# Rows laid out contiguously for the loads, the first logits chunk by chunk, and K'x four steps behind

## The chip, the cores and the metric

One Trainium2 chip runs the program on 8 cores. Each core takes one batch element, with its own copies of all weights, and no core talks to another. The metric is the device time of the slowest core in microseconds (us). On a core, TensorE (PE) multiplies, VectorE (DVE), ScalarE (ACT) and GpSimd (POOL) work beside it, and 16 DMA engines move data. Loads that turn f32 in memory into bf16 on chip are issued from POOL's queue; SyncE (SP) issues loads and stores of f32.

## The reference

Batch 8, N = 4096 rows, D = 1024. A linear attention with a full-width context, then a gated feed-forward layer; each is followed by an addition and a layer norm.

```
q   = softmax(x Wq, over the 1024 features)
k   = softmax(x Wk, over the 4096 rows)
ctx = (k^T (x Wv)) * 0.125            # 1024 x 1024
x1  = layernorm(x + (q ctx / 1024) Wo + bo)
xr, xk = mixes of x1 and of x1 shifted by one row
out = layernorm(x1 + sigmoid(xr Wr) * (relu(xk Wk')^2 Wv'))
```

## The kernel before

**Algebra.** k^T (x Wv) Wo is computed as (k^T x)(Wv Wo). So the first stage makes G = K'x, where K' is the unnormalised softmax of the keys with a running maximum; P = Wv Wo is made in between; then M = G P, and later q M.

**Tiling.** Rows of x come in 8 windows of T = 512 (`NW`), the 1024 key columns in 8 chunks of 128 (`NCH`). A step s is one window and one chunk, `w, c = s // 8, s % 8`; there are NS = 64. For a step PE does
- `k_step(s)`: 8 matmuls of 128x512, logits of the chunk, contracted over the 8 row groups of Wk (L338);
- `k_transpose(s)`: 4 transposes of the exponentials `kx` (L349), which `k_evict` (ACT, L624) copies to `kn`;
- `g_step(s)`: 8 matmuls of 128x512 of `kn` with the rows `xn` of x (L366), which `g_add` (DVE, L804 and L806) adds to `g_acc`.

Between them `k_max` (DVE, L786 to L792) takes the maximum and `k_exp` (ACT, L614) the exponential. `kn` has two buffers, `kx` eight. PSUM has 8 banks: 0 and 1 hold logits, 2 and 3 transposes, 4 to 7 products of `g_step` and of `p_product`.

**Order.** It is written out by hand for each engine. Window 0 is special: `k_first` (L324) takes the 8 contraction groups one after another as they arrive and fills all 8 banks, one per chunk, so no chunk's logits are complete before the last group has landed. Then transposes and `g_step` 0 to 7 follow, without `k_step` in between. From s = 8 on each round is k_step(s), k_transpose(s-1), g_step(s-2). At s = `P_STEP` = 32, PE makes the 128 matmuls of `p_product` (L381), whose 16 results ACT copies out (`p_evict`, L630). After the last step the queries follow (`q_tile`, L443); DVE in the meantime sums, inverts and scales (L817, L819, L957, L959, `g_scale` L823).

**Loads.** POOL's queue is first come, first served: eight pairs of a row group of `xT` (128 rows of 2 KB f32, written as 1 KB) and of Wk (128 rows of 4 KB, written as 2 KB), then `xn` of window 0, `xt` of window 1, `xn` of window 1. Each later `xt` waits for a count of finished `k_step` (`kmm`), each later `xn` for finished `g_step` (`gmm`); the 2 MB weight loads stand between them (`wavT` and `wo` behind `xn` of window 2, and `xt` of window 3 behind those). SP's first loads (`mur`, `muk`, `bo_b`) wait for 16 finished `k_step`.

Of the kernel before, what the change touches and what calls it, by code (L numbers as in the profile page):

```python
# [26 lines left out]
def build_nc():  # L27
# [5 lines left out]
    xT_h = dram_in("xT", [D, N])  # L33
    x_h = dram_in("x", [N, D])
    wq_h = dram_in("wq", [D, D])
    wk_h = dram_in("wk", [D, D])
    wavT_h = dram_in("wavT", [D, D])
    wo_h = dram_in("wo", [D, D])
    wrT_h = dram_in("wrT", [D, D])
    wkT_h = dram_in("wkT", [D, D])  # L40
    wvT_h = dram_in("wvT", [D, D])
# [566 lines left out]
    def scalar_program(e):  # L608
        def k_exp(s):
# [116 lines left out]
        for s in range(8):  # L726
            k_exp(s)
        for s in range(8):
            k_evict(s)
        for s in range(8, NS + 1):  # L730
# [359 lines left out]
```

## Time and profile before

| | us |
|---|---|
| three runs of the kernel before, median (lowest) | 947.39 (947.2) |
| the profiled execution | 948.62 |
| its slowest core, first to last instruction | 947.0 |
| the eight cores' spans | 943.5 to 947.0 |
| mean granted TensorE clock, all cores | 0.989 to 0.991 |
| PE busy on the slowest core | 900.2 |
| DVE, ACT, POOL busy | 596.8, 406.2, 60.4 |

In the views below, `[idle before <-releaser]` is how long the engine stood still before the row and what ended it. PEclk is the granted TensorE clock in parts of 2.4 GHz. DMA sizes are those written, in bf16 for POOL's loads; twice as much is read. "To landing" runs from the issue to the last byte.

### The profile page before, as it was taken

To read this page: it belongs to the slowest core of one execution; us is meant where nothing else is said; L and a number is where in the kernel's file an instruction comes from. 1 tells how busy PE (TensorE), PEld (TensorE's weight loads), DVE (VectorE), ACT (ScalarE), POOL (GpSimd) and SP (SyncE) were. 2 spreads that over 40 slices of the span, in tenths; PEclk is the share of its full clock that TensorE was granted. 3 is DMA by queue.
4 is the path that set the end of the run, shared out by engine and by line. 5 is a ranking of instruction groups with operands and counts; after the bars stand their busy time and mean duration, and the time that the engine had idled before them with its cause. 6 is when DMAs were issued, how large, how long until landed. Compare 5 with 4: busy or idle time off the path is not lost.

```text
span 947.0 us, 14293 instructions; the slowest of 8 cores (943.5 to 947.0 us)
## 1 busy us (share of the span) xinstructions
PE 900.2 (95%) x4672; PEld 437.4 (46%) x4672; DVE 596.8 (63%) x1004; ACT 406.2 (43%) x857; POOL 60.4 (6%) x94
## 2 busy tenths in 40 slices
PE   4699999999999997899999999999999999999995
PEld 1244444444444544445445445545544544544442
DVE  0366660466665366857677668677767768786754
ACT  0333433344435404545616526435444454526442
POOL 5010010010000000000100100100000000010000
PEclk9799999999999999999999999999999999999998
DMA  9969999289321621100430340150070061002022
GB/s 122 151 95 158 135 139 158 47 137 158 62 45 55 169 89 23 23 1 1 109 114 1 58 165 1 26 197 1 1 223 1 1 173 51 1 1 90 1 89 90
DMA packets 39880, 74.86 MB, mean 79 GB/s; under 512 B 3840, under 2 KB 20224, under 8 KB 39808
## 3 DMA queue, kind: packets, MB, share of 16 engines
q0 software_dynamic: 28368, 39.85, 28.4%
q1 hardware_dynamic: 11440, 34.09, 10.0%
q8 instruction: 40, 0.66, 0.3%
q14 instruction: 32, 0.26, 0.1%
HBM read 97.00 MB, written 16.78 MB: 120 GB/s over the span
## 4 chain that ended last, share of the span: by engine, by line
PE 86%; DVE 5%; issue 3%; DMA 2%; ACT 2%; POOL 1%; ACTq 0%; DVEq 0%; POOLq 0%
PE pd L366 12%; PE pd L443 11%; PE pd L513 11%; PE pd L483 10%; PE pd L338 10%; PE pd L547 10%; PE pd L534 10%; PE pd L415 3%; PE pd L381 3%; PE pd L499 3%; DMA wk_sb<-wk 2%; DVE xw L887 2%; PE pd L349 2%; PE pd L458 1%; DVE bs L868 1%
## 5 line engine op out<-in xcount | busy, mean ns | idle before, releaser
L366 PE MATMUL pd<-xn,kn 128*128 128x512 bf16 x512 | 123.4, 385 | 4.2 <-ACT kn L624 4.2
L547 PE MATMUL pd<-wv_sb,ka 128*128 128x512 bf16 x512 | 121.0, 379 | 0.0
L534 PE MATMUL pd<-wr_sb,xr 128*128 128x512 bf16 x512 | 120.9, 379 | 0.0
L483 PE MATMUL pd<-m_sb,qT 128*128 128x512 bf16 x512 | 112.9, 379 | 2.8 <-DVE xw L861 1.8
L443 PE MATMUL pd<-wq_sb,xq 128*128 128x512 bf16 x512 | 114.4, 379 | 1.0 <-DVE xw L861 1.0
L513 PE MATMUL pd<-xk,wk_sb 128*128 128x512 bf16 x512 | 112.8, 379 | 1.8 <-DVE xk L900 1.8
L338 PE MATMUL pd<-xt,wk_sb 128*128 128x512 bf16 x448 | 105.7, 379 | 0.0
L723 ACT ACTIVATE th<-pd 128x512 f32<-128x512 f32 x64 | 38.4, 601 | 130.8 <-PE pd L534 130.4
L806 DVE SCALAR_TENSOR_TENSOR g_acc<-g_acc,al,pd 128x512 f32<-128x512 f32 x112 | 83.5, 747 | 14.7 <-PE pd L366 1.7
L789 DVE TENSOR_REDUCE nmt<-pd 128x1 f32<-128x512 f32 x56 | 38.7, 692 | 80.4 <-PE pd L338 80.4
L624 ACT ACTIVATE kn<-pd 128x512 bf16<-128x512 bf16 x64 | 38.1, 598 | 112.6 <-PE pd L349 112.6
L483 PEld LDWEIGHTS pd<-m_sb,qT 128*128 128x128 bf16 x512 | 49.9, 98 | 61.8 <-issue 3.7
L547 PEld LDWEIGHTS pd<-wv_sb,ka 128*128 128x128 bf16 x512 | 50.1, 98 | 60.5 <-issue 0.5
L513 PEld LDWEIGHTS pd<-xk,wk_sb 128*128 128x128 bf16 x512 | 49.4, 98 | 60.0 <-issue 2.3
L443 PEld LDWEIGHTS pd<-wq_sb,xq 128*128 128x128 bf16 x512 | 49.4, 98 | 56.5 <-issue 1.5
L658 ACT ACTIVATE qn<-pd,nmx 128x1024 bf16<-128x1024 f32 x32 | 35.6, 1113 | 90.5 <-DVE nmx L841 90.3
L534 PEld LDWEIGHTS pd<-wr_sb,xr 128*128 128x128 bf16 x512 | 50.1, 98 | 50.7
L366 PEld LDWEIGHTS pd<-xn,kn 128*128 128x128 bf16 x512 | 48.1, 99 | 52.0 <-issue 7.4
L338 PEld LDWEIGHTS pd<-xt,wk_sb 128*128 128x128 bf16 x448 | 43.8, 98 | 52.6
L861 DVE SCALAR_TENSOR_TENSOR xw<-pd,rq,xw 128x512 f32<-128x512 f32 x64 | 47.6, 745 | 29.4 <-PE pd L483 29.1
L918 DVE SCALAR_TENSOR_TENSOR th<-th,pd 128x512 f32<-128x512 f32 x64 | 43.9, 685 | 32.4 <-PE pd L547 32.3
L898 DVE SCALAR_TENSOR_TENSOR xr<-pd,mur_sb,hr 128x512 bf16<-128x512 f32 x64 | 47.9, 749 | 22.3 <-ACT hk L697 22.3
(82 smaller groups left out, 1035.0 us busy)
## 6 DMA issues: line engine op xcount, KB each, us to landing
xw<-x SPq DMA_DIRECT2D x32, 512.0 KB, 7.0
out<-xw SPq DMA_DIRECT2D x32, 512.0 KB, 3.1
xn<-x POOLq DMA_DIRECT2D x8, 1024.0 KB, 11.5
xq<-xT POOLq DMA_DIRECT2D x8, 1024.0 KB, 9.9
xt<-xT POOLq DMA_DIRECT2D x7, 1024.0 KB, 22.0
wk_sb<-wk POOLq DMA_DIRECT2D x8, 256.0 KB, 14.6
wavT_sb<-wavT POOLq DMA_DIRECT2D x1, 2048.0 KB, 24.5
wo_sb<-wo POOLq DMA_DIRECT2D x1, 2048.0 KB, 37.0
```

The costliest lines, as they stand in the source:

```text
L338: m = e.matmul(bank(k_bank(s)), wk[:, i * D + 128 * c:i * D + 128 * (c + 1)], xt[w % 2][:, i * T:(i + 1) * T], start=(i == 0), stop=(i == 7))
L366: m = e.matmul(bank(4 + 2 * (s % 2) + h), kn[s % 2][:, t * 128:(t + 1) * 128], xn[w % 2][:, t * D + 512 * h:t * D + 512 * (h + 1)], start= ...
L443: m = e.matmul(bank(b + h), xq[:, i * T + 128 * t:i * T + 128 * (t + 1)], wq[:, i * D + 512 * h:i * D + 512 * (h + 1)], start=(i == 0), st ...
L483: m = e.matmul(bank(2 + h), qT[:, d * T + 128 * t:d * T + 128 * (t + 1)], m_sb[:, d * D + 512 * h:d * D + 512 * (h + 1)], start=(d == 0), ...
L513: i = e.matmul(bank(m % 2), wk2[:, k * D + 128 * m:k * D + 128 * (m + 1)], xk[:, k * T:(k + 1) * T], start=(k == 0), stop=(k == 7))
L534: m = e.matmul(bank(4 + j % 2), xr[w % 2][:, k * T + 128 * t:k * T + 128 * (t + 1)], wr[:, k * D + 512 * h:k * D + 512 * (h + 1)], start=( ...
L547: m = e.matmul(bank(6 + j % 2), ka[:, k * T + 128 * t:k * T + 128 * (t + 1)], wv2[:, k * D + 512 * h:k * D + 512 * (h + 1)], start=(k == 0 ...
L789: e.tensor_reduce(nmt[:, s % 2:s % 2 + 1], bank(k_bank(s)), AX.X, ALU.max, negate=True).then_inc(vmx, 1)
L806: e.scalar_tensor_tensor(g, g, al[w % 2][:, c:c + 1], b, ALU.mult, ALU.add).then_inc(gac, 1)
L861: e.scalar_tensor_tensor(xs, bank(2 + h), rq[w % 2][:, t:t + 1], xs, ALU.mult, ALU.add).then_inc(uev, 1)
L898: e.scalar_tensor_tensor(xr[w % 2][:, c * T:(c + 1) * T], h, mur[:, c:c + 1], hr[c % 2][:, 0:T], ALU.mult, ALU.add)
L918: e.scalar_tensor_tensor(th[j % 4][:], th[j % 4][:], 1.0, bank(6 + j % 2), ALU.add, ALU.mult).then_inc(zt, 1)
```

## The change

Five edits, all of the first stage and of its loads.

1. All inputs and weights are laid out in memory by the host so that each load reads one contiguous piece per partition. A window of `xT` or `x` and a whole weight become 128 rows of 16 KB or 32 KB instead of 512 or 1024 rows of 2 KB or 4 KB. Wk is blocked by output chunk.
2. The first loads are four pieces of `xt` with two row groups each (`l_first`), and eight pieces of Wk, one per chunk (`l_wk`). Their order is: xt piece 0, Wk 0, xt pieces 1 to 3, Wk 1 to 3, `xn` of window 0, Wk 4 to 7, `xt` of window 1.
3. `k_first` goes. Window 0 uses `k_step` like the others, with banks 0 and 1.
4. `g_step` runs four steps behind `k_step` (`LAG`), and stands ahead of it in a round. `kn` has eight buffers. The loop runs to NS + 4.
5. The waits around `p_product` and the order of `g_add`, `k_max`, `k_exp` and `k_evict` follow.

```diff
-        for i in range(8):
-            e.dma_start(out=xt[0][:, i * T:(i + 1) * T], in_=xT_h[i * 128:(i + 1) * 128, 0:T]
-                        ).then_inc(l_first[i], 16)
-            e.dma_start(out=wk[:, i * D:(i + 1) * D], in_=wk_h[i * 128:(i + 1) * 128, :]
-                        ).then_inc(l_first[i], 16)
+        load_first(0)
+        load_wk(0)
+        for i in range(1, 4):
+            load_first(i)
+        for c in range(1, 4):
+            load_wk(c)
         load_xn(0)
+        for c in range(4, 8):
+            load_wk(c)
         load_xt(1)
...
         def k_step(s):
             w, c = s // 8, s % 8
-            if c == 0:
+            if w == 0:
+                e.wait_ge(l_wk[c], 16)
+            elif c == 0:
                 e.wait_ge(l_xt[w % 2], xt_loaded(w))
-            if s < 10:
-                e.wait_ge(tev, s - 1)
-            else:
+            if s >= 2:
                 e.wait_ge(kex, s - 1)
             for i in range(8):
-                m = e.matmul(bank(k_bank(s)), wk[:, i * D + 128 * c:i * D + 128 * (c + 1)],
+                if s == 0 and i % 2 == 0:
+                    e.wait_ge(l_first[i // 2], 16)
+                m = e.matmul(bank(s % 2), wk[:, c * D + 128 * i:c * D + 128 * (i + 1)],
                              xt[w % 2][:, i * T:(i + 1) * T], start=(i == 0), stop=(i == 7))
...
-            if s in (P_STEP - 2, P_STEP - 1):
-                e.wait_ge(pev, 14 if s == P_STEP - 2 else 16)
+            if s in (P_STEP - LAG, P_STEP - LAG + 1):
+                e.wait_ge(pev, 16)
             elif s >= 2:
                 e.wait_ge(gac, 2 * (s - 1))
...
-        k_first()
-        k_transpose(0)
-        for s in range(8):
-            if s < 7:
-                k_transpose(s + 1)
-            g_step(s)
-        for s in range(8, NS + 2):
+        for s in range(NS + LAG):
             if s == P_STEP:
                 p_product()
+            if s >= LAG:
+                g_step(s - LAG)
             if s < NS:
                 k_step(s)
-            if 9 <= s <= NS:
+            if 1 <= s <= NS:
                 k_transpose(s - 1)
-            if s >= 10:
-                g_step(s - 2)
...
-        for s in range(8, NS + 2):
+        for s in range(NS + LAG):
+            if s >= LAG:
+                g_add(s - LAG)
             if s < NS:
                 k_max(s)
-            if s >= 10:
-                g_add(s - 2)
```

**Place 1, PE, the first window.** Before, at the end of `k_first` (kx_59 and kx_60 are the first two buffers of `kx`, kn_67 the first of `kn`):

```order
L324 MATMUL pd<-xt_56,wk_sb 128x512 [waits l_first7]
L324 MATMUL pd<-xt_56,wk_sb 128x512 x7
L349 MATMUL pd<-id_b,kx_59 128x128 [waits ini,kex]
L349 MATMUL pd<-id_b,kx_59 128x128 x3
L349 MATMUL pd<-id_b,kx_60 128x128 [waits kex]
L349 MATMUL pd<-id_b,kx_60 128x128 x3
L366 MATMUL pd<-xn_53,kn_67 128x512 [waits l_xn0,tev,kex]
L366 MATMUL pd<-xn_53,kn_67 128x512 x7
```

Now, from `k_step(3)` on (L331 is `k_step`, L342 `k_transpose`, L357 `g_step`):

```order
L331 MATMUL pd<-xt_56,wk_sb 128x512 [waits l_wkc3,kex]
L331 MATMUL pd<-xt_56,wk_sb 128x512 x7
L342 MATMUL pd<-id_b,kx_61 128x128 [waits kex,tev]
L342 MATMUL pd<-id_b,kx_61 128x128 x3
L357 MATMUL pd<-xn_53,kn_67 128x512 [waits l_xn0,tev]
L357 MATMUL pd<-xn_53,kn_67 128x512 x7
L331 MATMUL pd<-xt_56,wk_sb 128x512 [waits l_wkc4,kex]
L331 MATMUL pd<-xt_56,wk_sb 128x512 x7
L342 MATMUL pd<-id_b,kx_62 128x128 [waits kex,tev]
L342 MATMUL pd<-id_b,kx_62 128x128 x3
```

The first `g_step` stood behind all 64 matmuls of window 0's logits; now it stands behind 32 of them, and the other 32 stand behind it.

**Place 2, PE, the end of `p_product`.** Before (L381):

```order
L381 MATMUL pd<-wo_sb,wavT_sb 128x512 [waits pev]
L381 MATMUL pd<-wo_sb,wavT_sb 128x512 x7
L338 MATMUL pd<-xt_56,wk_sb 128x512 [waits l_xt0,kex]
L338 MATMUL pd<-xt_56,wk_sb 128x512 x7
L349 MATMUL pd<-id_b,kx_66 128x128 [waits kex,tev]
L349 MATMUL pd<-id_b,kx_66 128x128 x3
L366 MATMUL pd<-xn_54,kn_67 128x512 [waits tev,pev]
```

Now (L372):

```order
L372 MATMUL pd<-wo_sb,wavT_sb 128x512 [waits pev]
L372 MATMUL pd<-wo_sb,wavT_sb 128x512 x7
L357 MATMUL pd<-xn_54,kn_71 128x512 [waits tev,pev]
L357 MATMUL pd<-xn_54,kn_71 128x512 x7
L331 MATMUL pd<-xt_56,wk_sb 128x512 [waits l_xt0,kex]
L331 MATMUL pd<-xt_56,wk_sb 128x512 x7
```

The `g_step` that waits for ACT's copies (`pev`) moved ahead of `k_step(32)`.

**Place 3, DVE, the end of the first stage.** Before, from `g_add(61)` on:

```order
L806 SCALAR_TENSOR_TENSOR g_acc<-g_acc,al_100,pd 128x512 [waits alp,gmm]
L806 SCALAR_TENSOR_TENSOR g_acc<-g_acc,al_100,pd 128x512 [waits gmm]
L806 SCALAR_TENSOR_TENSOR g_acc<-g_acc,al_100,pd 128x512 [waits alp,gmm]
L806 SCALAR_TENSOR_TENSOR g_acc<-g_acc,al_100,pd 128x512 [waits gmm]
L817 TENSOR_TENSOR sacc<-sacc,al_100 128x8 [waits kex,alp,vsa]
L819 TENSOR_TENSOR sacc<-sacc,sw_102 128x8 [waits vsa]
L957 RECIPROCAL sinv<-sacc 128x8 [waits vsa]
L959 TENSOR_SCALAR sinv<-sinv 128x8 [waits vsa]
L823 TENSOR_SCALAR gs<-g_acc,sinv 128x1024 [waits siv,kmm,gac]
L823 TENSOR_SCALAR gs<-g_acc,sinv 128x1024 [waits gac]
L806 SCALAR_TENSOR_TENSOR g_acc<-g_acc,al_100,pd 128x512 [waits alp,gmm]
L806 SCALAR_TENSOR_TENSOR g_acc<-g_acc,al_100,pd 128x512 [waits gmm]
```

Now, from `g_add(60)` on:

```order
L787 SCALAR_TENSOR_TENSOR g_acc<-g_acc,al_106,pd 128x512 [waits alp,gmm]
L787 SCALAR_TENSOR_TENSOR g_acc<-g_acc,al_106,pd 128x512 [waits gmm]
L798 TENSOR_TENSOR sacc<-sacc,al_106 128x8 [waits kex,alp,vsa]
L800 TENSOR_TENSOR sacc<-sacc,sw_108 128x8 [waits vsa]
L934 RECIPROCAL sinv<-sacc 128x8 [waits vsa]
L936 TENSOR_SCALAR sinv<-sinv 128x8 [waits vsa]
L804 TENSOR_SCALAR gs<-g_acc,sinv 128x1024 [waits siv,kmm,gac]
L804 TENSOR_SCALAR gs<-g_acc,sinv 128x1024 [waits gac]
L787 SCALAR_TENSOR_TENSOR g_acc<-g_acc,al_106,pd 128x512 [waits alp,gmm]
L787 SCALAR_TENSOR_TENSOR g_acc<-g_acc,al_106,pd 128x512 [waits gmm]
L787 SCALAR_TENSOR_TENSOR g_acc<-g_acc,al_106,pd 128x512 [waits alp,gmm]
L787 SCALAR_TENSOR_TENSOR g_acc<-g_acc,al_106,pd 128x512 [waits gmm]
```

One `g_add` stood behind the sums and two scalings; now three do (61, 62 and, next, 63).

## Rows read from the trace of the kernel before

**Rows 1.** Page: busy time of the engines.
```profile
PE 900.2 (95%) x4672; PEld 437.4 (46%) x4672; DVE 596.8 (63%) x1004; ACT 406.2 (43%) x857; POOL 60.4 (6%) x94
```

**Rows 2.** Who waited for whom: engine line waited for, us, times, longest.
```profile
PE pd L324 <- DMA wk_sb<-wk: 15.2, 5, 8.3
...
PE pd L366 <- ACT kn L624: 4.2, 1, 4.2
```

**Rows 3.** Timeline of the head: start us, us, engine, line, operation.
```profile
8.26 3.57 PE L324 MATMUL pd<-xt,wk_sb 128*128 128x512 bf16 x8 [8.26 <-DMA wk_sb<-wk]
...
9.59 0.66 POOL L252 DMA_DIRECT2D wk_sb<-wk  x1
10.11 0.89 POOL L241 DMA_DIRECT2D xn<-x  x1
...
40.30 3.57 PE L366 MATMUL pd<-xn,kn 128*128 128x512 bf16 x8 [4.22 <-ACT kn L624]
```

**Rows 4.** Timeline of PE, a full round of the loop.
```profile
66.63 1.89 PE L338 MATMUL pd<-xt,wk_sb 128*128 128x512 bf16 x8
...
68.58 1.89 PE L366 MATMUL pd<-xn,kn 128*128 128x512 bf16 x8
...
70.31 1.89 PE L338 MATMUL pd<-xt,wk_sb 128*128 128x512 bf16 x8
```

**Rows 5.** Stretches: busy per engine, PEclk, DMA share, GB/s.
```profile
0.00:31.40 31.40, 16.34 (x56) 5.76 (x56) 0.00 (x0) 0.00 (x0) 12.20 (x28) 0.95 0.96 130
...
36.60:45.80 9.20, 5.50 (x16) 2.24 (x17) 1.70 (x3) 4.53 (x13) 0.00 (x0) 0.50 1.10 156
45.80:51.70 5.90, 5.90 (x37) 3.03 (x36) 4.11 (x6) 1.57 (x3) 0.00 (x0) 0.96 1.02 120
```

**Rows 6.** DMA issues of the head: KB each, us to landing.
```profile
wk_sb<-wk POOLq DMA_DIRECT2D x1, 256.0 KB, 21.8
...
xn<-x POOLq DMA_DIRECT2D x1, 1024.0 KB, 26.5
```

**Rows 7.** DMA queue in 258:270 (xT's rows alone), then in 71:84 (weights alone).
```profile
q0 software_dynamic: 1040, 1.05, 58.2%
...
q0 software_dynamic: 1018, 2.05, 105.2%
```

**Rows 8.** Page: DMA queues: packets, MB, share of 16 engines.
```profile
q0 software_dynamic: 28368, 39.85, 28.4%
...
q8 instruction: 40, 0.66, 0.3%
```

**Rows 9.** Timeline of POOL, and landing of those loads.
```profile
59.06 0.75 POOL L241 DMA_DIRECT2D xn<-x  x1 [24.20 <-PE pd L366]
...
83.77 0.88 POOL L236 DMA_DIRECT2D xt<-xT  x1 [22.20 <-PE pd L338]
...
xt<-xT POOLq DMA_DIRECT2D x1, 1024.0 KB, 23.6
```

**Rows 10.** Timeline at the end of p_product, PE and ACT.
```profile
171.47 1.89 PE L338 MATMUL pd<-xt,wk_sb 128*128 128x512 bf16 x8
171.73 0.60 ACT L630 ACTIVATE p_sb<-pd 128x512 bf16<-128x512 f32 x1 [1.13 <-PE pd L381]
```

**Rows 11.** Timeline of PE at the end of the first stage.
```profile
285.45 1.89 PE L338 MATMUL pd<-xt,wk_sb 128*128 128x512 bf16 x8
...
289.57 0.38 PE L349 MATMUL pd<-id_b,kx 128*128 128x128 bf16 x4 [0.29 <-ACT kx L614]
289.81 3.61 PE L366 MATMUL pd<-xn,kn 128*128 128x512 bf16 x16
```

**Rows 12.** Timeline of DVE there.
```profile
288.53 1.61 DVE L806 SCALAR_TENSOR_TENSOR g_acc<-g_acc,al,pd 128x512 f32<-128x512 f32 x2
290.94 1.61 DVE L806 SCALAR_TENSOR_TENSOR g_acc<-g_acc,al,pd 128x512 f32<-128x512 f32 x2 [0.80 <-PE pd L366]
...
295.05 1.40 DVE L806 SCALAR_TENSOR_TENSOR g_acc<-g_acc,al,pd 128x512 f32<-128x512 f32 x2
```

More of the change, by code:

```diff
@@ L31, in dram_in @@
         return nc.dram_tensor(name, shape, F32, kind="ExternalInput").ap()
[L33 to L41, printed above, removed]
+    xT_h = dram_in("xT", [NW, 128, 8 * T])
+    x_h = dram_in("x", [NW, 128, NT * D])
+    wk_h = dram_in("wk", [128, 8 * D])
+    wq_h = dram_in("wq", [128, 8 * D])
+    wavT_h = dram_in("wavT", [128, 8 * D])
+    wo_h = dram_in("wo", [128, 8 * D])
+    wrT_h = dram_in("wrT", [128, 8 * D])
+    wkT_h = dram_in("wkT", [128, 8 * D])
+    wvT_h = dram_in("wvT", [128, 8 * D])
     bo_h = dram_in("bo", [D])
@@ L75, in build_nc @@
     kx = [bf(f"kx{i}", 176 + i, T) for i in range(8)]
-    kn = [bf(f"kn{i}", 184 + i, T) for i in range(2)]
+    kn = [bf(f"kn{i}", 184 + i, T) for i in range(8)]
     xw = [f32(f"xw{i}", [96, 112, 80][i], NT * D) for i in range(3)]
@@ L145, in build_nc @@
     l_xt = [sem("l_xt0"), sem("l_xt1")]
-    l_first = [sem(f"l_first{i}") for i in range(8)]
+    l_first = [sem(f"l_first{i}") for i in range(4)]
+    l_wk = [sem(f"l_wkc{i}") for i in range(8)]
     l_xn = [sem("l_xn0"), sem("l_xn1")]
@@ L375, in p_product @@
                 r, h = q // 2, q % 2
-                if q < 4:
-                    e.wait_ge(gac, 2 * (P_STEP - 3) if q < 2 else 2 * (P_STEP - 2))
-                else:
+                if q == 0:
+                    e.wait_ge(gac, 2 * (P_STEP - LAG))
+                elif q >= 4:
                     e.wait_ge(pev, q - 3)
@@ L621, in k_evict @@
             e.wait_ge(tmm, s + 1)
-            if s >= 2:
-                e.wait_ge(gmm, 2 * (s - 1))
-            e.activation(kn[s % 2][:], bank_bf(t_bank(s))[:, 0:T], ACT.Copy, bias=0.0,
+            if s >= 8:
+                e.wait_ge(gmm, 2 * (s - 7))
+            e.activation(kn[s % 8][:], bank_bf(2 + s % 2)[:, 0:T], ACT.Copy, bias=0.0,
                          scale=1.0).then_inc(tev, 1)
@@ L724, in r_tanh @@
                          scale=0.5).then_inc(thv, 1)
[L726 to L730, printed above, removed]
+        for s in range(NS + 1):
             if s == P_STEP:
                 p_evict()
-            if s >= 9:
+            if s >= 1:
                 k_evict(s - 1)
@@ L941, in z_stats @@
                 e.tensor_scalar(ve2[w % 2][:, r], m[:, r, 1], EPS, None, ALU.add).then_inc(vv2, 1)
-        for s in range(8):
-            k_max(s)
-        for s in range(8):
-            g_add(s)
-        for s in range(8, NS + 2):
+        for s in range(NS + LAG):
+            if s >= LAG:
+                g_add(s - LAG)
             if s < NS:
                 k_max(s)
-            if s >= 10:
-                g_add(s - 2)
             if s % 8 == 1 and 9 <= s < NS:
@@ L1066, with rows @@
     nc = _NC_CACHE
+    def rows(a):
+        a = np.asarray(a, np.float32)
+        return np.ascontiguousarray(a.reshape(8, 128, D).transpose(1, 0, 2)).reshape(128, 8 * D)
     base = {
[L1068 to L1074 removed]
+        "wq": rows(L0_attn_Wq),
+        "wk": np.ascontiguousarray(np.asarray(L0_attn_Wk, np.float32).reshape(8, 128, 8, 128)
+                                   .transpose(1, 2, 0, 3)).reshape(128, 8 * D),
+        "wavT": rows(np.asarray(L0_attn_Wv).T),
+        "wo": rows(L0_attn_Wo),
+        "wrT": rows(np.asarray(L0_ffn_W_r).T),
+        "wkT": rows(np.asarray(L0_ffn_W_k).T),
+        "wvT": rows(np.asarray(L0_ffn_W_v).T),
         "bo": np.ascontiguousarray(np.asarray(L0_attn_bo, np.float32)),
```

61 lines of the change are left out of this document (21 added, 40 removed).

## The prediction

> **What bounds the kernel now.** I read the page's busy times first. PE is busy 900.2 of 947.0 us [rows 1], so an edit pays only where it takes PE's idle or slow time away, or PE's work; the change leaves PE the same matmuls. Next, who waited for whom: PE's only long wait is for Wk's pieces at the start, 15.2 us, and 4.2 us for the first copy of `kn` [rows 2]. The timeline shows the head: the first matmul at 8.26, the last piece of Wk issued at 9.59, the first `g_step` at 40.30 [rows 3]. That piece landed 21.8 us after its issue, at 31.4; `xn` of window 0, issued at 10.11, at 36.6 [rows 3, 6]. Last, a round of the loop: `k_step` at 66.63, `g_step` at 68.58, next `k_step` at 70.31 [rows 4]. A round is 3.68 us: 1.73 (70.31 - 68.58) for `g_step`, as much for `k_step` with its 8 like matmuls, 0.22 for the transposes. PE stands still nowhere in it. So all that can be won lies ahead of 66.63, which is `k_step(11)`.
>
> **How the new head runs.** Everything hangs on when `xn` of window 0 has landed; call that Y. Ahead of it come 2 MB (written size) of xt and Wk 0 to 3, as PE needs them: `k_step` 0 to 3 (6.9 us of matmuls) run as pieces arrive and end before Y, at no cost. The order of PE shows `g_step(0)` as the next thing behind `k_step(3)` and its neighbours, waiting for `l_xn0`. After Y, PE owes four rounds for s = 4 to 7, three for s = 8 to 10, and `g_step(7)`, before `k_step(11)`: 7 x 3.68 + 1.73 = 27.5 us.
>
> PE will have stood still before Y, so its clock is low again. Before, it was granted 0.50 in 36.6 to 45.8, after PE had stood still 4.22 us, and 0.96 in 45.8 to 51.7 [rows 3, 5]. From 40.30 to 45.8 plus 8% of the next 5.9 us (0.04 missing of a drop of 0.5) is 6.0 us at half speed, so 3.0 us lost. I take the same loss; if the pieces come so evenly that the clock holds, it is 0.
>
> So `k_step(11)` starts at Y + 30.5. Before it now stand `g_step` 0 to 7, where there were 0 to 8; one `g_step`, 1.73, is still owed and is paid at the end. The gain of the head is 66.63 - 1.73 - 30.5 - Y = 34.4 - Y.
>
> **Y.** It is the mark of 3 MB (3.15 million bytes) on the queue. Before, the third MB landed at 31.4 with Wk's last piece: upper bound. But by 31.4 the engines had moved 130 GB/s x 31.4 = 4.08 million bytes [rows 5]; by bytes the mark is 3.15 / 0.130 = 24.2. The 7.2 us between are a lag: a load lands when the slowest of 16 engines is through, while the others work ahead on `xn`. Lower bound 24.2. What the longer rows do to this is open, as no load here reads 16 KB rows. Those with 1 KB and 2 KB rows (written) differ little when alone: 58.2% of 12 us for 1.05, which is 7.0 us, and 105.2% of 13 us for 2.05, 7.0 us for the same 1.05 [rows 7]. So I count no gain in pace, but a third of the lag, because fewer and larger pieces lie ahead of `xn` and it is issued sooner: Y = 24.2 + 2/3 x 7.2 = 29.0. Head: 34.4 - 29.0 = +5.4 us.
>
> The Trainium skill (DMA: Bandwidth & Descriptors, Specifications) puts the smallest transfer at line rate at 512 B. By that rule all rows of before are long enough already and the new layout gives nothing; the pair of rows of this trace agrees with it, 7.0 us beside 7.0.
>
> Is `xt` of window 1 in time for `k_step(8)`? PE comes to it at Y + 4 x 3.68 + 1.73 + 3.0 = Y + 19.5. Behind `xn` come 2 MB, 14.0 us at 7.0. In time, with 5.5 us to spare, so the new bound here is PE. Wk 4 is 1.8 us behind `xn`, under the slow `g_step(0)`.
>
> **Place 2, the end of `p_product`.** `g_step(28)` now waits for the sixteenth copy. Before, PE went on at 171.47 while ACT copied until 172.33 [rows 10]. It will start about 0.2 after that, at 172.55: 1.1 us lost. All of PE stands behind it.
>
> **Place 3, the end of the stage.** DVE's sums and two scalings took from the end of one pair of adds, 292.55, to the next at 295.05: 2.5 us [rows 12]. Now `g_add(60)` goes ahead of them. On the old axis it ends at 290.14, so `g_add(61)` starts at 292.65 and ends, at 1.40, at 294.05. `g_step(63)` waits for it. Without the wait it would start after `g_step` 61 and 62, at 289.81 + 2 x 1.73 = 293.27 [rows 11]. With 0.1 for the signal that is 0.9 us lost. The first query tile stands behind it, with all that follows. `g_add(62)` and (63) end some 3 us after that; `q_transpose(0, 0)`, which waits for them, stands behind 32 more matmuls, 6.9 us. The deferred `g_step` was counted above.
>
> **The loads of window 3.** `xt` of window 3 landed at 83.77 + 23.6 = 107.4, and `k_step(24)` wanted it at 66.63 + 13 x 3.68 = 114.5: 7.1 us of cover [rows 4, 9]. The chain ahead of it (`xn` of window 2, `wavT`, `wo`) started at 59.06, when `g_step(7)` was done [rows 9], and took 48.3 us to this landing. Now `g_step(7)` ends at `k_step(11)`'s start, 59.5, so the landing is at 107.8, and `k_step(24)` comes at 59.5 + 47.8 = 107.3. The cover is gone: 0.5 us lost, up to 2.5 if SP's small loads, now issued 7 us sooner, take more of it. Later windows have no 4 MB of weights ahead of an `xt` with so little time; `xn` of window 3 is wanted 14 us later still.
>
> **Nothing else.** Eight `kn` buffers relax a wait that PE did not feel in the loop. `g_add` and `k_max` change places on DVE, but of a round's 3.68 us its two adds take only 1.61 [rows 12]. From the queries on, orders are the same and x's rows for them land under PE's work. Building the addresses of 14 loads instead of 18 happens beside landing data.
>
> **The sum.** 5.4 - 1.1 - 0.9 - 0.5 = 2.9 us. The profiled execution's 948.62 becomes 945.7; I set the change against the median of the runs, 947.39, which the profile exceeds by 1.2: **944.5**.
>
> **The rivals.**
>
> *The lag goes with the small pieces.* If sixteen engines keep step once their work is eight equal rows each, Y is near 24.2 and the head gives 10.2 us; with `k_step(24)`'s wait unchanged or gone the sum is 7.7 to 8.2: 939.4. For it: 4.08 million bytes had been moved when 3.15 had landed. Against: the lag was there with 2 KB rows too. A Y below 24.2 needs a better pace than any row shows.
>
> *The layout and the order give nothing.* Y = 31.4, head +3.0, and 2.5 are lost at the other places: 946.9; with the wait at `k_step(24)` at its 2.5, 948.9.
>
> *Slower: long rows are handled badly.* The only long pieces in the trace are instruction fetches, 40 of 16 KB at 0.3% of 16 x 947 us, 1.1 us each; POOL's loads need 28.4% of it for 28368 packets, 0.15 us for 1.4 KB written, so 2.8 KB read [rows 8]. Reading 16 KB costs 0.87 by the second and 1.1 by the first, 1.3 times as much. Then the chain to window 3 takes 48.3 x 1.3 = 62.8 us, `k_step(24)` waits 15 us, and Y moves by 2 us: 947.4 - 2.9 + 14.5 + 2 = 961. It decides from a chain of 51 us on, where the wait eats the 2.9. Slower by over 2% (966.4) needs 1.45 times.
>
> **How the numbers follow.** Y between 27 and 31 with a small wait at window 3, 942.5 to 946.5: 0.50. Lag gone, 939 to 942.5: 0.17, and below it 0.04. Nothing or a little slower, 946.5 to 949: 0.21. Slower through late loads, above 949: 0.08. The range 938.5 to 949 leaves out 0.12. 2% is 19 us, about what a measurement of this kernel can tell from no change; the head's idle and slow time that could be won is less than that. Faster by over 2%: 0.01; slower by over 2%: 0.02; within: 0.97.
>
> **What would show it.** In the changed profile: PE's wait for `xn` before the first `g_step`, ending near 29; PEclk 0.5 after it; `k_step(11)` near 59.5; a wait of PE of about 1 us for `p_sb`'s last copy and for `g_acc` before the last `g_step`; PE waiting 0 to 2.5 us for `xt` near 107; rounds of 3.68 elsewhere, and the span from the first query matmul to the end as before. I am wrong if Y lies outside 24 to 31.4, if the clock stays up before Y, or if a wait for a load turns up in the loop.

## The result and the profile after

The changed kernel takes 941.36 us (median, 940.32 to 942.3) beside 947.4 of the kernel before in the same series: ratio 0.9934, 95% interval [0.9914, 0.9953]. That is 6.0 us faster, within the 2%, and about twice the 2.9 us of the forecast (944.5; range 938.5 to 949). Five more runs in a later series (e5 below) gave 0.9928 [0.9915, 0.994]. The profiled execution took 940.41, its slowest core (core 3) 938.8; all eight lie between 937.1 and 938.8. Against 947.0 before, that is 8.2 us; the other 2.2 us lie in where the two profiled executions stand to their medians (1.2 above, 1.0 below). In some executions half of the chip runs at a lower clock and takes longer; these are left out, which leaves e10 below without a ratio.

Busy times, then the DMA queues with packets, MB and share of 16 engines (page of the changed kernel):

```profile
PE 897.2 (96%) x4672; PEld 436.5 (47%) x4672; DVE 597.1 (64%) x1004; ACT 407.7 (43%) x857; POOL 49.2 (5%) x90
...
q0 software_dynamic: 5904, 39.85, 25.5%
```

Against [rows 1, 8]: the same matmuls, PE 3.0 us less busy with them since fewer ran at half speed; the same bytes on POOL's queue in 5904 packets instead of 28368, in 25.5% of the engines' time instead of 28.4%. Both shares are of the slowest core; on the eight cores they are 25.4 to 26.9% and 28.3 to 31.6%.

PE's waits of the changed kernel (line waited for, us, times, longest):

```profile
PE pd L331 <- DMA wk_sb<-wk: 10.5, 2, 9.6
...
PE pd L331 <- DMA xt<-xT: 3.0, 3, 1.6
...
PE pd L357 <- DMA xn<-x: 1.7, 1, 1.7
...
PE pd L357 <- ACT p_sb L615: 0.8, 1, 0.8
PE pd L357 <- DVE g_acc L787: 0.8, 1, 0.8
```

The 15.2 and 4.2 us of [rows 2] have become 10.5, 3.0 and 1.7, and the two small waits at places 2 and 3 are there.

Its head (timeline of PE; the third row is `g_step(0)`, the fourth `k_step(4)`, the fifth `k_step(11)`, then `k_step(13)` and `(14)`):

```profile
9.62 1.01 PE L331 MATMUL pd<-xt,wk_sb 128*128 128x512 bf16 x2 [9.62 <-DMA wk_sb<-wk]
...
17.52 3.57 PE L331 MATMUL pd<-xt,wk_sb 128*128 128x512 bf16 x8 [0.85 <-DMA wk_sb<-wk]
...
27.52 1.89 PE L357 MATMUL pd<-xn,kn 128*128 128x512 bf16 x8 [1.69 <-DMA xn<-x]
29.24 1.89 PE L331 MATMUL pd<-xt,wk_sb 128*128 128x512 bf16 x8
...
54.98 1.89 PE L331 MATMUL pd<-xt,wk_sb 128*128 128x512 bf16 x8
...
62.33 1.89 PE L331 MATMUL pd<-xt,wk_sb 128*128 128x512 bf16 x8
...
66.01 1.89 PE L331 MATMUL pd<-xt,wk_sb 128*128 128x512 bf16 x8
```

`k_step(1)` (17.52) still runs at half speed; before `g_step(0)` PE stood still 1.69 us, and its 8 matmuls took 1.89, full speed. `k_step(11)` follows 27.46 us after. Rounds are 3.68 (66.01 - 62.33).

The stretches of [rows 5], same columns, in the changed kernel:

```profile
0.00:31.40 31.40, 16.23 (x65) 6.12 (x66) 4.31 (x7) 5.95 (x12) 9.25 (x24) 1.00 0.94 137
36.60:45.80 9.20, 9.20 (x52) 4.49 (x51) 4.93 (x8) 2.70 (x6) 0.53 (x1) 1.00 0.78 133
```

137 GB/s instead of 130 at the start, and a granted clock of 1.00 where it was 0.50. The first row takes in `g_step(0)`, also at 1.00. How fast PE was is surer read from its matmuls: in 17.50:21.00 the view gives 1.00 as well, and `k_step(1)` there took 3.57 us for 8.

POOL's issues that answer to [rows 9], and the landing of the second:

```profile
55.68 0.53 POOL L236 DMA_DIRECT2D xn<-x  x1 [12.45 <-PE pd L357]
...
72.12 0.53 POOL L233 DMA_DIRECT2D xt<-xT  x1 [14.85 <-PE pd L331]
```
```profile
xt<-xT POOLq DMA_DIRECT2D x1, 1024.0 KB, 27.2
```

`xt` of window 3 landed at 72.1 + 27.2 = 99.3, 43.6 us after the issue of `xn` of window 2; before it was 48.3. PE came to `k_step(24)` at 102.8 without a wait.

The ends of `p_product` and of the stage ([rows 10, 11]), PE:

```profile
159.09 1.89 PE L357 MATMUL pd<-xn,kn 128*128 128x512 bf16 x8 [0.84 <-ACT p_sb L615]
...
279.15 3.61 PE L357 MATMUL pd<-xn,kn 128*128 128x512 bf16 x16
283.54 1.89 PE L357 MATMUL pd<-xn,kn 128*128 128x512 bf16 x8 [0.77 <-DVE g_acc L787]
```

The account: head 66.63 - 1.73 - 54.98 = 9.9 us won, 0.8 and 0.8 lost, 8.3 in all; the spans say 8.2. So nothing else of size moved.

### The profile page after: what moved, and what is told of

Same layout as the page of the kernel before. It is cut to its first block, busy times and chain, and to the rows that moved or that the text cites. A ratio compares the mean times of both kernels' runs of the same rounds, so it can differ in the third digit from the quotient of the medians.

```text
span 938.8 us, 14288 instructions; the slowest of 8 cores (937.1 to 938.8 us)
## 1 busy us (share of the span) xinstructions
PE 897.2 (96%) x4672; PEld 436.5 (47%) x4672; DVE 597.1 (64%) x1004; ACT 407.7 (43%) x857; POOL 49.2 (5%) x90
## 3 DMA queue, kind: packets, MB, share of 16 engines
q0 software_dynamic: 5904, 39.85, 25.5%
## 4 chain that ended last, share of the span: by engine, by line
PE 87%; DVE 5%; issue 3%; DMA 2%; ACT 1%; POOL 1%; ACTq 0%; DVEq 0%; POOLq 0%
PE pd L357 11%; PE pd L434 11%; PE pd L331 11%; PE pd L504 11%; PE pd L474 11%; PE pd L538 10%; PE pd L525 10%; PE pd L406 3%; PE pd L372 3%; PE pd L490 3%; DMA xn<-x 2%; DVE xw L868 2%; PE pd L342 1%; PE pd L449 1%; DVE bs L849 1%
## 5 line engine op out<-in xcount | busy, mean ns | idle before, releaser
L331 PE MATMUL pd<-xt,wk_sb 128*128 128x512 bf16 x512 | 125.1, 387 | 13.5 <-DMA wk_sb<-wk 10.5
L357 PE MATMUL pd<-xn,kn 128*128 128x512 bf16 x512 | 120.8, 379 | 3.3 <-DMA xn<-x 1.7
L787 DVE SCALAR_TENSOR_TENSOR g_acc<-g_acc,al,pd 128x512 f32<-128x512 f32 x112 | 82.7, 747 | 40.4 <-PE pd L357 29.2
L331 PEld LDWEIGHTS pd<-xt,wk_sb 128*128 128x128 bf16 x512 | 50.2, 99 | 76.8 <-issue 19.0
L357 PEld LDWEIGHTS pd<-xn,kn 128*128 128x128 bf16 x512 | 47.3, 98 | 49.9 <-issue 4.4
L899 DVE SCALAR_TENSOR_TENSOR th<-th,pd 128x512 f32<-128x512 f32 x64 | 43.8, 684 | 32.6 <-PE pd L538 32.5
## 6 DMA issues: line engine op xcount, KB each, us to landing
xn<-x POOLq DMA_DIRECT2D x8, 1024.0 KB, 10.5
```

The lines of the kernel that those rows point to most:

```text
L331: m = e.matmul(bank(s % 2), wk[:, c * D + 128 * i:c * D + 128 * (i + 1)], xt[w % 2][:, i * T:(i + 1) * T], start=(i == 0), stop=(i == 7))
L357: m = e.matmul(bank(4 + 2 * (s % 2) + h), kn[s % 8][:, t * 128:(t + 1) * 128], xn[w % 2][:, t * D + 512 * h:t * D + 512 * (h + 1)], start= ...
L787: e.scalar_tensor_tensor(g, g, al[w % 2][:, c:c + 1], b, ALU.mult, ALU.add).then_inc(gac, 1)
L899: e.scalar_tensor_tensor(th[j % 4][:], th[j % 4][:], 1.0, bank(6 + j % 2), ALU.add, ALU.mult).then_inc(zt, 1)
```

## The experiments

e1 to e4 ran together on a chip where the kernel before takes 955.59 us; e5 to e8 and e9 to e12 where it takes 947.62 and 947.79, as in the forecast. So ratios are compared across the first group and the others, times only within one.

**e1 and e2: the layout alone, the order alone.** e1 is the kernel before with the new layout:

```diff
-            e.dma_start(out=xt[w % 2][:].rearrange("p (c n) -> p c n", c=8),
-                        in_=xT_h.rearrange("(c p) n -> p c n", p=128)[:, :, T * w:T * (w + 1)]
-                        ).then_inc(l_xt[w % 2], 16)
+            e.dma_start(out=xt[w % 2][:], in_=xT_h[w]).then_inc(l_xt[w % 2], 16)
```

(and so for all loads); e2 is the changed kernel with these lines the other way round, so with rows as before in all but Wk.

> The kernel before with the contiguous layout alone; loads of the head in the old order and sizes. Theory: both parts matter; the layout alone lets the 3 MB mark land earlier than 31.4 by the saving of fewer pieces per load, 1 to 3 us, and the head stays the old one, so the time falls by that: ratio to before 0.997 to 0.999. Rival (the layout gives the whole gain of the head): the mark falls to about 27.5 and the ratio to 0.994 to 0.996. Rival (the layout gives nothing): 31.4 and a ratio of 1.000.

> The changed kernel with x, xT and all weights but Wk laid out as before (rows of 2 and 4 KB read); order, sizes of the head's loads and LAG as changed. Theory: xn of window 0 lands 1 to 3 us later than the 27.5 of the changed kernel, and the 4 MB of weights ahead of xt of window 3 take 48 us instead of 43.6, so that it lands near 105 and k_step(24), wanted at about 104 to 105, waits 0 to 3 us; time 3 to 5 us above the changed kernel, ratio to before 0.996 to 0.999. Rival (order alone does it): landing near 27.5, no wait at k_step(24), ratio 0.993.

e1: 950.68 us, ratio 0.9945 [0.9922, 0.9968]. e2: 952.76, ratio 0.9949 [0.9928, 0.997]. PE in e1, `g_step(0)` and `k_step(11)`:

```profile
37.17 3.57 PE L359 MATMUL pd<-xn,kn 128*128 128x512 bf16 x8 [4.22 <-ACT kn L617]
...
63.27 1.89 PE L331 MATMUL pd<-xt,wk_sb 128*128 128x512 bf16 x8
```

With nothing but longer rows the head of the slowest core came 3.1 to 3.4 us sooner than in [rows 3, 4] (40.30 and 66.63); the 4.22 us and the slow matmuls stayed. The two profiles are of different series: over the eight cores `g_step(0)` starts at 37.1 to 38.4 in e1, at 38.0 to 40.4 in the kernel before, 2.5 us apart by the medians. The span of e1's slowest core is 948.7 all the same, since its mean granted clock from 400 to 900 us was 0.99; on core 4, where it was 1.00, the span is 942.8. In e2, `xt` of window 3 came late; PE at `k_step(24)`, then POOL's issues of the chain and the landing:

```profile
110.41 3.57 PE L339 MATMUL pd<-xt,wk_sb 128*128 128x512 bf16 x8 [5.18 <-DMA xt<-xT]
```
```profile
57.97 0.75 POOL L238 DMA_DIRECT2D xn<-x  x1 [12.10 <-PE pd L365]
...
74.41 0.88 POOL L233 DMA_DIRECT2D xt<-xT  x1 [13.92 <-PE pd L339]
```
```profile
xt<-xT POOLq DMA_DIRECT2D x1, 1024.0 KB, 35.8
```

The chain took 74.4 + 35.8 - 58.0 = 52.2 us instead of 43.6, and PE paid 5.18, with 8 matmuls at half speed (3.57) behind it. Five of the eight cores waited there, 3.1 to 5.2 us. So each half of the change makes the kernel faster alone, and the order with short rows does run into the wait that the forecast named.

**e3: two steps behind.** `LAG = 2` in the changed kernel.

> The changed kernel with g_step two steps behind instead of four. PE then stops for xn of window 0 behind k_step(1) instead of k_step(3). Theory: two k_steps and two transposes (3.9 us) that ran ahead of the landing at 27.5 now run behind it, PE stands still from about 21.5 to 27.5, long enough that its clock falls, 3 us more; of that two g_steps less are owed at the end, but they are the same work. So the span is 5 to 7 us longer than the changed kernel's 938.8: ratio to before 0.999 to 1.001. Rival (the lag only loosens waits in the loop): 0 to 1 us longer.

1020.82 us, ratio 1.0672 [1.0646, 1.0699]: 65 us slower than the kernel before, far above what was expected. PE's waits, then two rounds:

```profile
PE pd L357 <- ACT kn L609: 61.9, 62, 1.1
```
```profile
62.30 1.89 PE L357 MATMUL pd<-xn,kn 128*128 128x512 bf16 x8 [0.98 <-ACT kn L609]
64.03 1.89 PE L331 MATMUL pd<-xt,wk_sb 128*128 128x512 bf16 x8
65.75 0.39 PE L342 MATMUL pd<-id_b,kx 128*128 128x128 bf16 x4
67.14 1.89 PE L357 MATMUL pd<-xn,kn 128*128 128x512 bf16 x8 [1.00 <-ACT kn L609]
```

Rounds of 4.84 (67.14 - 62.30). In the kernel before two steps were enough because `k_step` stood between a transpose and the `g_step` that reads its copy. Edit 4 put `g_step` first in the round; with two steps it now asks for the copy of the transposes issued right before it. The larger distance is not only for the head: it pays for the new place of `g_step`.

**e4: `xn` behind all of Wk.** `load_xn(0)` stands behind `load_wk` 4 to 7.

> The changed kernel with xn of window 0 loaded behind all eight pieces of Wk. It lands at the 4 MB mark, near 33.4 instead of 27.5. PE stands still from 25.8 to 33.4. Theory (the clock falls when PE stands still that long, and it did not in the changed kernel because it stood still only 1.7 us): granted clock 0.5 for about 6 us behind the landing, k_step(11) at 33.4 + 27.5 + 3.0 = 63.9, span 8.9 us above the changed kernel's. Rival (no such loss): k_step(11) at 60.9, span 5.9 us above.

953.7 us, ratio 0.9982 [0.9964, 1.0001]. `g_step(0)`, `k_step(4)`, `k_step(11)`:

```profile
34.23 2.29 PE L357 MATMUL pd<-xn,kn 128*128 128x512 bf16 x5 [8.29 <-DMA xn<-x]
...
37.58 1.89 PE L331 MATMUL pd<-xt,wk_sb 128*128 128x512 bf16 x8
...
63.32 1.67 PE L331 MATMUL pd<-xt,wk_sb 128*128 128x512 bf16 x7
```

The landing of `xn` sets the head, as the forecast had it: 34.23 + 27.46 + 1.6 for a `g_step(0)` of 3.35 us (37.58 - 34.23) at half speed instead of 1.73. On the eight cores the loss was 1.5 to 2.8 us, always after at least 6.5 us of standing still. With the layout alone the ratio was 0.9945 (e1), so the new order gains only with `xn` ahead of the second half of Wk.

**e5: the changed kernel again,** as the base of e6 to e8.

> The changed kernel once more, on the same chip as the next three, as their base. On record stands its ratio 0.9934 to the kernel before. Theory: the account of the two traces (8.1 us, of which 9.9 is won at the head, 1.0 lost at the end of p_product, 0.8 before the last g_step) holds on every chip, so the ratio is 0.991 to 0.994, and in the trace g_step(0) starts between 26 and 28.5 with less than 2.5 us of waiting ahead of it. Rival: the head differs with the chip's DMA by some us; then the ratio comes out at 0.995 to 0.998 with g_step(0) near 30.

940.72 us, ratio 0.9928 [0.9915, 0.994]. Its slowest core:

```profile
25.81 3.50 PE L357 MATMUL pd<-xn,kn 128*128 128x512 bf16 x8 [1.97 <-DMA xn<-x]
29.10 2.01 PE L331 MATMUL pd<-xt,wk_sb 128*128 128x512 bf16 x8
...
54.96 1.89 PE L331 MATMUL pd<-xt,wk_sb 128*128 128x512 bf16 x8
```

Here the clock did fall: `xn` was 1.7 us earlier than on the slowest core of the first profile, and `k_step(11)` came at the same time, 29.15 after `g_step(0)`. Six of the eight cores lost nothing (27.46), one 0.4. So the clock's part is 0 to 1.7 us by core and execution.

**e6: the two small waits taken out.**

```diff
-            if s >= LAG:
+            if s >= LAG and s != P_STEP:
                 g_step(s - LAG)
             if s < NS:
                 k_step(s)
             if 1 <= s <= NS:
                 k_transpose(s - 1)
+            if s == P_STEP:
+                g_step(s - LAG)
```

DVE likewise, and `g_scale` 1, 3 and 5 behind the last `g_add`.

> The changed kernel with two orders moved. At s = 32, g_step(28) and g_add(28) stand behind k_step(32) and k_max(32) instead of ahead of them, so that k_step(32), which needs nothing of P, covers ACT's last copy. At the end of the stage, g_scale(1), (3) and (5) stand behind the last g_adds. The work is the same. Theory: the two waits of PE in the changed kernel, 0.84 us for p_sb's last copy and 0.77 us for g_acc, are real losses that the new order brought; both vanish and the kernel is 1.6 us shorter than e5: ratio to e5 0.9983. Rival A: the scalings that I put behind the adds are now late for the products that read them, or q_max is late behind them; the wait returns as one for another buffer in the first query tiles, and the gain is 0.8 us or less. Rival B: nothing, 0 us, because the first query tiles stand behind something else than PE's order.

939.15 us, ratio 0.9912 [0.9899, 0.9926]; against e5 1.6 us, as expected. PE behind `p_product`, and at the end of the stage:

```profile
159.22 1.89 PE L331 MATMUL pd<-xt,wk_sb 128*128 128x512 bf16 x8
...
279.28 5.34 PE L357 MATMUL pd<-xn,kn 128*128 128x512 bf16 x24
284.46 7.07 PE L434 MATMUL pd<-wq_sb,xq 128*128 128x512 bf16 x32
```

Both waits are gone and none took their place.

**e7: PE kept at work.** To e4 come 30 matmuls ahead of `g_step(0)`:

```diff
+            if s == 0:
+                e.wait_ge(tev, 1)
+                for _ in range(30):
+                    e.matmul(bank(7), kn[0][:, 0:128], xt[0][:, 0:T], start=True, stop=True)
```

> e4_xn_late with 30 more matmuls of 128x512 that nobody reads (on kn and xt, into bank 7, which holds nothing yet), put between the first transposes of k_step(3) and g_step(0), where PE stood still for 8.29 us in e4. Full speed makes them 6.5 us, half speed 13. Same loads, same wait for xn (g_step(0) started at 34.23 there). Theory: the clock falls because PE stands still; with this work it stays at 1.00, g_step(0) takes 1.9 us for its 8 matmuls instead of 3.4, and k_step(11) starts at the landing of xn + 27.5 instead of + 29.1: 1.6 us less than e4, ratio to the kernel before 0.9965 beside e4's 0.9982. Rival: the clock has not fully risen there for another reason than the idle time; the matmuls of g_step(0) are as slow as in e4 and the time is that of e4 or longer.

946.75 us, ratio 0.9993 [0.9984, 1.0003], not to be told from e4's. The slowest core, then core 0:

```profile
25.14 6.64 PE L351 MATMUL pd<-xt,kn 128*128 128x512 bf16 x30
34.34 3.51 PE L361 MATMUL pd<-xn,kn 128*128 128x512 bf16 x8 [2.56 <-DMA xn<-x]
```
```profile
32.10 1.89 PE L361 MATMUL pd<-xn,kn 128*128 128x512 bf16 x8 [1.46 <-DMA xn<-x]
33.83 1.89 PE L331 MATMUL pd<-xt,wk_sb 128*128 128x512 bf16 x8
```

On six cores the clock held, behind gaps of 0.3 to 1.6 us, where in e4 all eight lost: standing still is the cause. But on the two cores whose `xn` came last (34.34 and 33.66) the 30 matmuls ended 2.6 and 2.5 us too soon and the clock fell. One of them is the slowest core, and it makes the time of this execution (948.84, the longest of eleven). In seven of the eleven no core took over 945.4, so there the clock may have held on all, and still 945.97 to 947.03 us are no better than e4 by the ratios. e4 was not run on this chip; what the held clock is worth in time stays open. As a remedy it didn't reach every core; as a test of the cause it holds.

**e8: three steps behind.** `LAG = 3`.

> The changed kernel with LAG = 3 instead of 4. In e3, with 2, each round took 4.83 us instead of 3.68, because g_step stands ahead of k_step and waits for the copy of the transposes that PE issued just before. Theory: with 3 a whole k_step (1.73 us) stands between those transposes and the g_step, more than the 1.0 us of waiting seen in e3 with 2; rounds are 3.68 again, and only the head changes: k_step(3) stands behind g_step(0), PE stands still 1.7 us longer before xn's landing, perhaps with a fallen clock for 1.6 us more. One g_step fewer is owed at the end, so the total is 0 to 3.4 us longer than e5: k_step(3) moves behind the landing (+1.73), and the clock (0 to +1.6). Ratio to e5 1.000 to 1.0036. Rival: 3 is not enough either for PE's waits on exp and copies, rounds of more than 3.75 us turn up, and the kernel is over 4 us longer than e5.

942.67 us, ratio 0.995 [0.9938, 0.9963], to e5 1.0022: inside what was expected. The slowest core, `g_step(0)`, `k_step(3)`, then `k_step(11)` and `k_step(12)`; below them `g_step(0)` on core 0:

```profile
27.60 3.57 PE L357 MATMUL pd<-xn,kn 128*128 128x512 bf16 x8 [4.83 <-DMA xn<-x]
30.97 3.16 PE L331 MATMUL pd<-xt,wk_sb 128*128 128x512 bf16 x8
...
61.65 1.89 PE L331 MATMUL pd<-xt,wk_sb 128*128 128x512 bf16 x8
...
65.32 1.89 PE L331 MATMUL pd<-xt,wk_sb 128*128 128x512 bf16 x8
```
```profile
26.53 1.89 PE L357 MATMUL pd<-xn,kn 128*128 128x512 bf16 x8 [3.10 <-DMA xn<-x]
```

Rounds are 3.67 again, so three steps carry the new order, and the fourth earns 2 us at the head: `k_step(3)` then runs before the landing. The slowest core stood still 4.83 us and lost 2.9 (27.60 to 61.65 is 34.05; at full speed 27.46 + 3.68 = 31.14), very nearly the 3.0 of the forecast.

**e9 and e10: what of a row counts.** e9 is e2 with each window of `xT` as one dense block of 2 MB, so rows of 2 KB that lie one behind the other; e10 is the changed kernel with rows of 4 KB in `xT` and 8 KB in `x` and the weights.

```diff
-    xT_h = dram_in("xT", [D, N])
+    xT_h = dram_in("xT", [NW, D, T])
```
```diff
-    xT_h = dram_in("xT", [NW, 128, 8 * T])
+    xT_h = dram_in("xT", [NW, 4, 128, 2 * T])
```

> e2 (the new order, with rows of 2 KB and 4 KB) with one more change: the host puts each window of xT in one dense block of 2 MB, so that its rows of 2 KB follow each other in memory instead of standing 16 KB apart. x and the weights are dense already. The pieces are as many and as short as in e2. Theory: what the longer rows save is a fixed cost of each piece. From the queue's rows of e2 and of the changed kernel: 28.2% of 16 x 949.7 us for 28304 packets, 25.5% of 16 x 938.8 us for 5904, so 455 us for 22400 packets, 20 ns each. Then e9 is as e2: queue share near 28%, xn of window 0 landed at 29 to 30, the load of xt of window 3 near 110, k_step(24) waiting 3 to 5.5 us, ratio 0.993 to 0.997. Rival: it is the place in memory that counts; then the queue's share falls towards 25.5%, xn lands near 27, and k_step(24) doesn't wait: ratio 0.992 to 0.994.

> The changed kernel with rows half as long in x (8 KB) and a quarter as long in xT (4 KB) and in the weights but Wk (8 KB); all blocks dense. Packets of POOL's queue: xT 15 whole windows x 512, x 8 x 256, weights 6 x 512, and the 1536 of the first pieces (xt and Wk) that stay: about 14300 instead of 5904. Theory, at 20 ns a packet: share of the queue 25.5% + 8400 x 0.020 / (16 x 939) = 26.6%; the chain from xn of window 2 to xt of window 3 takes 43.6 + a good third of the 8.6 us between e2 (52.2) and the changed kernel, near 47, so this xt lands at 102 to 104 and k_step(24), which comes at 102.8 in the changed kernel, waits 0 to 1.5 us. Head: xn at 27 to 28. Total 0 to 2 us longer than the changed kernel, ratio 0.993 to 0.995. Rival: only rows below a certain length are slow, and 4 KB is enough; then all is as in the changed kernel and the share is 25.5%.

e9: 944.8 us, ratio 0.997 [0.9956, 0.9983]. e10: 941.32 and 941.19, no ratio; by these it is as the changed kernel. DMA queue, landing of `xt` of window 3, `g_step(0)` and `k_step(24)` in e9; then queue and landing in e10:

```profile
q0 software_dynamic: 28304, 39.85, 28.2%
```
```profile
xt<-xT POOLq DMA_DIRECT2D x1, 1024.0 KB, 32.5
```
```profile
27.34 2.29 PE L365 MATMUL pd<-xn,kn 128*128 128x512 bf16 x5 [2.76 <-DMA xn<-x]
...
106.19 1.89 PE L339 MATMUL pd<-xt,wk_sb 128*128 128x512 bf16 x8 [1.97 <-DMA xt<-xT]
```
```profile
q0 software_dynamic: 14992, 39.85, 26.4%
```
```profile
xt<-xT POOLq DMA_DIRECT2D x1, 1024.0 KB, 27.5
```

Placing short rows densely doesn't cheapen them: 28.2% as in e2. What is paid for goes with the number of pieces. From e9 to the changed kernel it is (0.282 x 942.3 - 0.255 x 938.8) x 16 us for 22400 packets, 19 ns each. One core alone is a weak witness, though: the share of the changed kernel's slowest core is 25.5% in the first profile and 26.9% in e5, with the same packets, and with the latter the same sum gives 9 ns. Share times span times 16, as a mean of the eight cores, is 3864 and 3877 us in the two profiles of the changed kernel, 4081 in e10 and 4297 in e9. By these means a piece costs 19 ns between e9 and the changed kernel and 23 ns between e10 and it.

The chain to window 3 took 73.4 + 32.5 - 57.0 = 48.9 us on the slowest core of e9, 72.9 + 27.5 - 56.4 = 44.0 in e10, 43.6 in the changed kernel; as means of eight cores 47.2, 43.4 and 42.0. The differences to the changed kernel are 5.3 (5.2 by the means) and, by the means, 1.4 us. 3584 pieces of 2 and 4 KB instead of 512 long ones are 3072 x 19 ns / 16 = 3.6 of the 5.3 us, the rest is open; e10's 1280 pieces more are 1.5, which is all of its 1.4.

The landing of `xn` hardly followed: `g_step(0)` started at 25.9 to 27.3 on the eight cores of e9, at 25.7 to 27.0 in e5, so my 29 to 30 was wrong. That e2 had it at 29.1 to 30.1 can be its chip or the rows 16 KB apart; that wasn't told apart.

**e11 and e12: `xn` of window 0 in four pieces,** alone and with e6.

```diff
-        load_xn(0)
+        for t in range(NT):
+            e.dma_start(out=xn[0][:, t * D:(t + 1) * D], in_=x_h[0][:, t * D:(t + 1) * D]
+                        ).then_inc(l_xnt[t], 16)
```

> The changed kernel with xn of window 0 loaded in four pieces of 128 rows of x (4 KB a row), a semaphore each, and g_step(0) going over these four outermost, so that its first two matmuls can start with the first piece. Theory: the pieces land about 1.8 us apart, the last at the old landing; PE's gap before g_step(0) ends some 4 us earlier or vanishes, g_step(0) is nearly done when the last piece lands, and k_step(4) follows 0.45 us after that instead of 1.73: the head is 1.3 us shorter, and no core falls to half speed after the gap (which cost 1.7 us on the slowest core of e5). Ratio 0.9914 to 0.9921 beside 0.9928. Rival: four short loads cost more on the queue than one (512 packets instead of 128, at 20 ns x 384 / 16 = 0.5 us) and land late with the slowest engine's lag; gain under 0.5 us.

> e11 and e6 together: the split xn of window 0, and the two moved orders at p_product's end and before the queries. Theory: the gains add, as they lie at three places one after another on PE: 1.6 (e6, measured 940.72 - 939.15) + 1.3 to 2.5: ratio 0.9895 to 0.9905, near 937.5. Rival: a shorter head brings k_step(24) back before xt of window 3 (landed 3.5 us ahead of its use in the changed kernel), which takes the gain; then as e6, 0.9912.

e11: 942.73 us, ratio 0.9945 [0.9932, 0.9958], 1.6 us slower than e5 by the ratios, whose intervals still overlap. e12: 938.81, ratio 0.9911 [0.9897, 0.9925], the same as e6. PE in e11:

```profile
24.88 1.46 PE L362 MATMUL pd<-xn,kn 128*128 128x512 bf16 x6
27.20 0.59 PE L362 MATMUL pd<-xn,kn 128*128 128x512 bf16 x2 [0.87 <-DMA xn<-x]
29.40 2.74 PE L334 MATMUL pd<-xt,wk_sb 128*128 128x512 bf16 x8 [1.60 <-DMA wk_sb<-wk]
```

`g_step(0)` did start before all of `xn` had landed, and the wait for it shrank to 0.87. But the next thing PE needs is Wk 4, which came 2.2 us behind `xn` (29.40 - 27.20) and had been hidden by that very `g_step(0)`. The wait went there, 1.60 us, and on this core the clock fell behind it; on five of the eight cores there was no such wait. On e12's slowest core it was 1.84 us. My theory left the cover out; the rival (dear short loads) named the wrong reason.

## Why the prediction was half right

**The direction and the structure held.** The head is set by the landing Y of `xn`, and `k_step(11)` comes 27.5 us after it plus what the clock costs: 27.46 (first profile), 29.15 (e5), 29.09 (e4). The order paid elsewhere what the forecast said: 0.84 for 1.1 at the end of `p_product`, 0.77 for 0.9 before the last `g_step`, and e6 showed both as real time, 1.6 us. Rounds stayed at 3.68.

**The step that failed: "I count no gain in pace".** e9 is the change without it (the new order, rows as short as before) and took 944.8 us. With long rows the same kernel takes 3.4 to 4.0 us less (e9's ratio 0.997 against 0.9928 and 0.9934). On the slowest cores of e9 and of the first profile, both with `xn` at 27.3 to 27.5, the difference is the 1.97 us of waiting at `k_step(24)` and 1.46 us of clock behind `g_step(0)` (28.92 instead of 27.46 to `k_step(11)`). The term "0.5 us lost" for window 3 became 0: the chain took 43.6 us instead of 48.3. That the layout gives nothing, as I read it, is refuted by e1: 0.9945 from the layout alone.

The working went wrong where it compared 7.0 with 7.0 us per MB [rows 7], and from this concluded that a row's length is free. For the same bytes the weights' stretch has 519 pieces fewer; at 19 ns each over 16 engines that is 0.6 of the 7.0 us, which the different load (58.2% and 105.2%) can have hidden. That was not tested. The rule of 512 B (the Trainium skill, DMA: Bandwidth & Descriptors, Specifications) seemed to settle it. The same page, in Why small descriptors are slow (HBM only), names a fixed overhead of about 3 cycles per packet; at the 850 MHz that its Specifications give this is an estimate of 3.5 ns. The runs show 19 to 23 for each piece less.

That e9 took 944.8 us where the forecast had 944.5 is luck in good part. Its wait at `k_step(24)`, 1.97 us, does lie in the forecast's 0.5 to 2.5, but its `k_step(11)` came at 56.26 where the forecast had 59.5: a head that was too slow and a wait that was too short made up for each other.

**Mis-sized: Y.** 27.5 instead of 29.0 on the slowest core, 25.7 to 27.5 on the eight. By bytes the mark is 3.15 / 0.137 = 23.0 instead of 24.2, as the pace at the start was 137 GB/s and not 130; the lag behind it was 4.5, where the forecast had 4.8. But this does not lay the 1.5 us to the longer rows: e9 has short rows and a pace of 133 to 138 GB/s on its cores, and its `xn` was there at 25.9 to 27.3 too. So the order of the loads brings Y down, and more than the third of the lag that was granted it.

**Mis-sized: the clock.** This is the largest term that was off in the first profile. 3.0 us were taken from a gap of 4.22; the gap was 1.69 and cost 0 in the first profile, 1.97 and cost 1.7 in e5. The forecast took the old gap's price over and never worked out how long PE would stand still. By its own sign, it is wrong "if the clock stays up before Y", and on all eight cores of the first profile and on seven of e5's the matmuls of `g_step(0)` ran at full speed. The term is right in kind, as e8 shows: a gap of 4.83 costs 2.9.

**The rivals.** "The lag goes" (939.4) missed the time by 2 us, less than the forecast did, and had a wrong reason: the lag only shrank from 7.2 to 4.5. "Nothing" and "long rows are handled badly" are refuted, the latter by the queue's share, which fell instead of rising by 1.3 times.

**What is open:** why the same gap costs the clock on one core and not on another, and the 1.7 us of e9's chain that the number of pieces does not give.

## What to carry to other kernels

A price per byte from one kernel's average hides a price per piece; take it from two row lengths under the same load and from all cores (one core gave 9 or 19 ns for the same thing), and if there is only one length, keep the gain of longer rows in the sum as a bound. A step moved ahead of another in a loop takes its distance to its producer with it: count what still stands between them (e3 against e8: a ratio of 1.0672 with 2 steps, 0.995 with 3). When a wait is taken away, ask which load lands next and what was hiding it (e11), and read the slowest core, as a remedy that misses it does not shorten that execution (e7). e6 is the version to keep: 0.9912.

## What was not expected of the hardware

- Each piece of 2 to 8 KB costs 19 to 23 ns more than its bytes do in a longer row, on a queue of loads that turn f32 into bf16: 4297, 4081 and 3864 (in e5 3877) us of engine time, as means of eight cores, for the same 39.85 MB in 28304, 14992 and 5904 packets. From core to core of one profile of the changed kernel this time differs by up to 6%.
- Whether TensorE's clock falls to 1.2 GHz is not told by the length of a gap alone: core 0 of e8 stood still 3.10 us and went on at 2.4 GHz (8 matmuls in 1.89), the slowest core of e5 1.97 us and went on at 1.2 GHz (3.50). The Trainium skill (TensorE: Matmul & The Clock Gate, What's actually happening) says of a kernel's start that one and the same kernel runs a varying number of matmuls at the low clock from run to run. The two profiles of the changed kernel show such a spread behind the gap before `g_step(0)`: 0 and 1.7 us lost on their slowest cores.
- The kernel before took 947.4 to 947.8 us in three series and 955.59 in a fourth; the ratios of the layout and of the order could still be read there, the times not. e1's profile shows where some of it lies: from 400 to 900 us six of its cores were granted 0.99 and took 945.4 to 948.7 us, two were granted 1.00 and took 942.8 and 943.2.
